# Expert outputs gated and scatter-added per token during the experts' stage, in place of gathers in the last stage

### Which function is being tuned?

```python
def reference(x, ...):
    x = x + _layernorm(_L0_attn_ref(_layernorm(x), ...))   # causal softmax attention, 16 heads of 16
    x = x + _layernorm(_L0_ffn_ref(_layernorm(x), ...))    # linear, with a pooled low-rank part
    x = x + _layernorm(_L1_attn_ref(_layernorm(x), ...))   # linear attention, 16 heads of 64, and an FFN
    return x + _layernorm(_L1_ffn_ref(_layernorm(x), ...)) # 8 experts, 2 a token

def _L1_ffn_ref(x, Wg, W1, b1, W2, b2):                    # n = 8192, d = 256, E = 8, K = 2, H = 1024
    cap = int(math.ceil(n * K / e * 1.05))
    xf = x.reshape(n, d)
    probs = jax.nn.softmax(xf @ Wg, axis=-1)
    topv, topi = jax.lax.top_k(probs, K)
    gates = topv / jnp.sum(topv, axis=-1, keepdims=True)
    eidx = topi.reshape(-1)
    oh = jax.nn.one_hot(eidx, e, dtype=jnp.int32)
    pos = jnp.sum(jnp.cumsum(oh, axis=0) * oh, axis=-1) - 1
    keep = pos < cap
    dest = jnp.where(keep, eidx * cap + pos, e * cap)
    buf = jnp.zeros((e * cap + 1, d)).at[dest].set(jnp.repeat(xf, K, axis=0))
    expert_in = buf[:e * cap].reshape(e, cap, d)
    h = jax.nn.gelu(jnp.einsum('ecd,edh->ech', expert_in, W1) + b1[:, None, :])
    y = jnp.einsum('ech,ehd->ecd', h, W2) + b2[:, None, :]
    gathered = concat(y.reshape(e * cap, d), zero row)[dest]
    w = (gates.reshape(-1) * keep)[:, None]
    return (gathered * w).reshape(n, K, d).sum(axis=1)
```

### What does the change do?

The slot's row in `rows_dram` grows by four columns (number of the token, two gates, first expert); empty slots carry a number past the last token and gates of zero. VectorE writes these columns in the linear layer, from an exponential of ScalarE's. In `experts` VectorE takes number and gate of each slot out of the loaded rows, GpSimd multiplies a group's outputs by the gates and adds each tile of 128 rows to the tokens' rows of `sums_dram` by an indirect transfer, one after the other, each waited for. `y_dram` with its stores is gone; the sums are cleared to zero in the softmax stage. SyncE loads six groups of the residual at the end of `experts`. `combine` loads one sum per token, four consecutive tokens to a partition, VectorE takes the statistics, GpSimd the power and the shift, ScalarE norms, VectorE adds the residual.

```diff
+NUMBER, GATES, FIRST = D, D + 1, D + 3
+RW = D + 4
+HELD = 6
...
+    rows_dram = nc.dram_tensor("expert_rows_scratch", (SLOTS, RW), F32).ap()
+
+    sums_dram = nc.dram_tensor("expert_sums_scratch", (N + P, D), F32).ap()
...
+def token_rows(dram):
+
+    return dram[0:N, :].rearrange("(g p j) d -> g p (j d)", p=P, j=G4)
...
                 def clear_rows(b):
                     sp.dma_start(zv[bass.ds(b, 1), :, :, :].rearrange("a p e d -> p (a e) d"),
-                                 zero[:, :].rearrange("p (a d) -> p a d", a=1).broadcast_to(
-                                     [P, SLOTS // P // B, D])).then_inc(zeroed, 16)
+                                 empty[:, :].rearrange("p (a d) -> p a d", a=1).broadcast_to(
+                                     [P, SLOTS // P // B, RW])).then_inc(zeroed, 16)
+                    sp.dma_start(of_batch(sv, b),
+                                 empty[:, 0:D].rearrange("p (a d) -> p a d", a=1).broadcast_to(
+                                     [P, TT, D])).then_inc(zeroed, 16)
...
+                def exp_gap(g):
+                    act.wait_ge(gap_ready, g + 1)
+                    nc.scalar.activation(ex_gap[:, :], gap[:, :], ACT.Exp).then_inc(ex_gap_ready, 1)
...
+                def gates(g, step):
+
+                    if step == 0:
+                        dve.wait_ge(ex_gap_ready, g + 1)
+                        dve.wait_ge(rows_ready, g + 1)
+                        route_chain.at = 11
+                        nc.vector.tensor_copy(rows[:, :, NUMBER], token[:, :])
+                        ins = nc.vector.tensor_scalar(total[:, :], ex_gap[:, :], 1.0, None, ALU.add)
+                    elif step == 1:
+                        route_chain.wait(dve, g)
+                        nc.vector.tensor_copy(rows[:, :, FIRST], which[:, 0, :])
+                        ins = nc.vector.reciprocal(rows[:, :, GATES], total[:, :])
+                    else:
+                        route_chain.wait(dve, g)
+                        nc.vector.tensor_scalar(token[:, :], token[:, :], float(G4 * P), None, ALU.add)
+                        ins = nc.vector.tensor_tensor(rows[:, :, GATES + 1], rows[:, :, GATES],
...
                     if 0 in tiles:
-                        if spaced:
-                            pool.wait_ge(rows_ready, g + 1)
+                        pool.wait_ge(rows_ready, g + 1)
                         pool.wait_ge(to_ready, g + 1)
...
                 last_norms(NGR - 1, 1)
-                scatter(NGR - 1, norm, range(G4), False)
+                keep_rows(NGR - 1, NGR - 1, units_last)
+                scatter(NGR - 1, range(G4), False)
...
+                        sp.sem_inc(begun, 1)
+                        sp.wait_ge(slots_known, i * NQ + q + 1)
+                        sp.sem_inc(begun, 1)
...
+                xv = token_rows(x3_dram)
+                for g in range(HELD):
+                    sp.dma_start(held[:, g, :, :].rearrange("p j d -> p (j d)"), xv[g]
+                                 ).then_inc(x3_held, 16)
+                sp.wait_ge(x3_held, 16 * HELD)
...
-                def store(i, q):
-                    e2, (t0, n) = q // NGR, GROUPS[q % NGR]
-                    for s in range(2):
-                        YU.wait_evacuated(act, i, 2 * q + s)
-                    act.dma_start(yv[bass.ds(i * 2 + e2, 1), :, t0:t0 + n, :].rearrange(
-                        "a p t d -> p (a t) d"), y[:, q % 2, 0:n, :]).then_inc(y_stored[q % 2], 16)
...
+            @block.gpsimd
+            def _(pool):
+                def turn(i, seq, more):
+                    for q in range(NQ):
+                        e2, (t0, n) = q // NGR, GROUPS[q % NGR]
+                        for s in range(2):
+                            YU.wait_evacuated(pool, i, 2 * q + s)
+                        pool.wait_ge(slots_known, i * NQ + q + 2)
+                        nc.gpsimd.tensor_tensor(
+                            y[:, q % 2, 0:n, :], y[:, q % 2, 0:n, :],
+                            gate[:, q % RING, 0:n].rearrange("p (j d) -> p j d", d=1).broadcast_to(
+                                [P, n, D]), ALU.mult).then_inc(gated, 1)
+                        pool.wait_ge(gated, i * NQ + q + 1)
+                        pool.sem_inc(begun, 1)
+                        for j in range(n):
+                            nc.gpsimd.indirect_dma_start(
+                                out=sums_dram,
+                                out_offset=bass.IndirectOffsetOnAxis(ap=number[:, q % RING, j:j + 1], axis=0),
+                                in_=y[:, q % 2, j, :], in_offset=None, bounds_check=N + P - 1,
+                                compute_op=ALU.add).then_inc(added, 16)
+
+                            pool.wait_ge(added, i * (2 * CT * 16) + (e2 * CT + t0 + j + 1) * 16)
+                            pool.sem_inc(begun, 1)
+                        pool.sem_inc(y_gone, 1)
+
+                turns(pool, turn)
...
+                def slots(i, q):
+
+                    e2, n = q // NGR, GROUPS[q % NGR][1]
+                    mine = expert[:, e2:e2 + 1]
+
+                    dve.wait_ge(y_gone, i * NQ + q + 1)
+                    nc.vector.tensor_scalar(number[:, q % RING, 0:n], rows[:, 0:n, NUMBER], 0.0, None,
+                                            ALU.add)
+                    nc.vector.scalar_tensor_tensor(out=halves[:, 0, 0:n], in0=rows[:, 0:n, FIRST],
+                                                   scalar=mine, in1=rows[:, 0:n, GATES],
+                                                   op0=ALU.is_equal, op1=ALU.mult)
+                    nc.vector.scalar_tensor_tensor(out=halves[:, 1, 0:n], in0=rows[:, 0:n, FIRST],
+                                                   scalar=mine, in1=rows[:, 0:n, GATES + 1],
+                                                   op0=ALU.not_equal, op1=ALU.mult
+                                                   ).then_inc(slot_step, 1)
+                    dve.wait_ge(slot_step, i * (NQ + 1) + q + 1)
+                    nc.vector.tensor_tensor(gate[:, q % RING, 0:n], halves[:, 0, 0:n], halves[:, 1, 0:n],
+                                            ALU.add).then_inc(slots_known, 1)
+
                 def finish(i, q):
                     e2, n = q // NGR, GROUPS[q % NGR][1]
 
-                    dve.wait_ge(y_stored[q % 2], i * (16 * NGR) + q // 2 * 16 + 16)
+
+                    dve.wait_ge(y_gone, i * NQ + q + RING - 1)
...
+                            if seq[k][0] == "T" and seq[k][2] == CD - 1:
+                                slots(i, seq[k][1])
...
+            @block.sync
+            def _(sp):
+
+                for g in range(NG):
+                    if g >= LOADS:
+                        sp.wait_ge(y_loaded[g % LOADS], 16 * (g // LOADS))
+                    sp.dma_start(flat(y[:, g, :, :]), sv[g]).then_inc(y_loaded[g % LOADS], 16)
+                    if g >= HELD:
+                        if g - HELD >= LNS:
+                            sp.wait_ge(x3_loaded[g % LNS], 16 * ((g - HELD) // LNS))
+                        sp.dma_start(flat(x3[:, g - HELD, :, :]), xv[g]
+                                     ).then_inc(x3_loaded[g % LNS], 16)
+
             @block.gpsimd
             def _(pool):
-                def gather(g):
-                    if g >= R:
-
-                        pool.wait_ge(out_ready, g - R + 1)
-                    for j in range(XG):
-                        t = g * XG + j
-                        for k, dst in enumerate((y1, y2)):
-                            nc.gpsimd.indirect_dma_start(
-                                out=dst[:, g % R, j, :], out_offset=None, in_=y_dram,
-                                in_offset=bass.IndirectOffsetOnAxis(ap=place[:, k, t:t + 1], axis=0)
-                            ).then_inc(gathered[g % R], 16)
-
-                gather(0)
-                gather(1)
                 for g in range(NG):
-                    if g + 2 < NG:
-                        gather(g + 2)
-                    ln.power(pool, 0, g)
-
-            @block.sync
-            def _(sp):
-                for g in range(NG):
-                    if g >= R:
-
-                        sp.wait_ge(stored[g % R], 16 * (g // R))
-                    sp.dma_start(x3[:, g % R, :, :], xv[g]).then_inc(x3_loaded[g % R], 16)
+                    lns[g % LNS].power(pool, 0, g // LNS)
 
             @block.scalar
             def _(act):
-                nc.scalar.activation(gap[:, :], gap[:, :], ACT.Exp).then_inc(exp_ready, 1)
+                def store(g):
+                    act.wait_ge(out_ready, g + 1)
+                    act.dma_start(ov[g], flat(y[:, g, :, :])).then_inc(stored, 16)
+
                 for g in range(NG):
-                    act.wait_ge(out_ready, g + 1)
-                    act.dma_start(ov[g], x3[:, g % R, :, :]).then_inc(stored[g % R], 16)
-                for s in stored:
-                    act.wait_ge(s, 16 * (NG // R))
+                    ln = lns[g % LNS]
```

(131 more changed lines are left out.)

100 lines of the change are left out of this document (51 added, 49 removed).

### Where does the old version spend its time?

One profiled execution on the slowest core, in us unless ns is written; L12 is line 12 of the kernel. 1 busy time (PEld: TensorE's weight loads), 2 busy tenths in 40 slices (PEclk: granted clock), 3 DMA queues, 4 the chain that ended last, 5 costly groups with the idle time before them and its releaser, 6 DMA issues. The chain is left out here.

```text
span 4761.6 us, 75292 instructions
## 1 busy us (share of the span) xinstructions
PE 4144.9 (87%) x26100; PEld 3059.6 (64%) x26100; DVE 2651.7 (56%) x7794; ACT 1876.6 (39%) x2968; POOL 1000.8 (21%) x1028
## 2 busy tenths in 40 slices
PE   5999999999974999999999999999997699999920
PEld 2344444444433777877777778877776698899920
DVE  4787788787843445554444455544444445455446
ACT  1566666566653333333333233333331323333300
POOL 3233334243323011111111111111111000000056
PEclk8899999898977999999999999999998899999965
DMA  4353343345302000000000000000000212112147
GB/s 72 69 90 66 60 78 80 53 69 88 68 19 72 1 19 19 19 19 15 13 15 11 10 15 14 13 13 10 12 8 8 91 64 65 61 61 66 43 134 159
DMA packets 174527, 221.54 MB, mean 47 GB/s; under 512 B 26860, under 2 KB 151755, under 8 KB 174144
## 3 DMA queue, kind: packets, MB, share of 16 engines
q1 hardware_dynamic: 135360, 163.41, 15.6%
q0 software_dynamic: 12288, 26.83, 2.3%
q10 hardware_dynamic: 26496, 26.22, 1.7%
HBM read 94.03 MB, written 77.73 MB: 36 GB/s over the span
## 5 line engine op out<-in xcount | busy, mean ns | idle before, releaser
L758 ACT ACTIVATE probs<-a_scores 128x1024 f32<-128x1024 f32 (+3 forms) x768 | 615.7, 812 | 383.5 <-PE a_scores L662 377.4
L919 DVE CUSTOM_DVE_ANT_0 a_scores<-a_scores,mask 128x384 f32<-128x384 f32 (+3 forms) x1024 | 481.4, 515 | 127.1 <-PE a_scores L648 119.9
L1846 DVE TENSOR_TENSOR l_a<-l_general,l_a 128x512 f32<-128x512 f32 x64 | 44.3, 692 | 737.1 <-PE l_general L1340 737.1
L662 PEld LDWEIGHTS a_scores<-q_st,k_st 50*128 50x128 f32 x1536 | 152.4, 195 | 414.5 <-issue 288.9
L662 PE MATMUL a_scores<-q_st,k_st 50*128 50x512 f32 (+3 forms) x1536 | 357.1, 463 | 34.7 <-issue 25.9
L922 DVE TENSOR_REDUCE mx<-a_scores 128x2 f32<-128x1024 f32 x256 | 311.2, 1224 | 120.8 <-PE a_scores L648 119.7
L231 POOL TENSOR_TENSOR l_ln_rstd<-l_ln_ve,minus_half 128x4 f32<-128x4 f32 x80 | 84.1, 1052 | 1308.9 <-DVE l_ln_ve L204 1308.7
L682 PE MATMUL a_out<-probs,v_aug 128*32 128x512 f32 (+3 forms) x3072 | 353.9, 535 | 3.3 <-POOL probs L851 3.2
L648 PE MATMUL a_scores<-k_st,q_st 48*128 48x512 f32 (+3 forms) x1536 | 311.9, 404 | 47.2 <-ACT probs L758 28.2
L2150 PE MATMUL e_out<-e_weights_hi,e_hT_lo 128*128 128x256 f32 x1088 | 304.1, 279 | 0.0
L2150 PE MATMUL e_out<-e_weights_lo,e_hT_hi 128*128 128x256 f32 x1088 | 304.0, 279 | 0.0
(11 more groups left out here) (232 smaller groups left out, 9470.9 us busy)
## 6 DMA issues: line engine op xcount, KB each, us to landing
q_st<-parts SPq DMA_DIRECT2D x192, 128.0 KB, 4.6
k_st<-parts SPq DMA_DIRECT2D x192, 128.0 KB, 6.6
expert_rows_scratch<-zero SPq DMA_DIRECT2D x8, 2176.0 KB, 12.9
e_weights<-in_L_ffn_W_dram SPq DMA_DIRECT2D x16, 1024.0 KB, 6.5
e_rows<-expert_rows_scratch SPq DMA_DIRECT2D x24, 384.0 KB, 3.3
expert_out_scratch<-e_y ACTq DMA_DIRECT2D x24, 384.0 KB, 2.5
x_in<-in_L_attn_x_dram SPq DMA_DIRECT2D x8, 1024.0 KB, 5.4
x_res<-in_L_attn_x_dram SPq DMA_DIRECT2D x8, 1024.0 KB, 5.3
```

The lines of the kernel that those rows point to most:

```text
L662: last = nc.tensor.matmul(psum_r[:, R.slot(u), h2, 0:w], k_st[rows, 2 * hg + pair, i * P:(i + 1) * P], q_st[rows, 2 * hg + pair, q0:q0 + w ...
L758: nc.scalar.activation(probs[:, k % 3, 2 * pair:2 * pair + 2, 0:w], psum_r[:, R.slot(u), :, 0:w], ACT.Exp).then_inc(R.evacuated[R.slot(u)], 1)
L919: last = nc.vector.tensor_tensor_reduce(s, s, mask[:, HALF - w:HALF], 1.0, LEAST, ALU.add, ALU.max, out[:, h2, :])
```

### What were the times without the change?

| what | value |
|---|---|
| median of 3 runs | 4776.01 us (4770.01 to 4785.22) |
| the profiled execution | 4763.35 us, span 4761.6 us |
| TensorE (PE) busy | 4144.9 us, 87% |
| VectorE (DVE) busy | 2651.7 us, 56% |
| ScalarE (ACT) busy | 1876.6 us, 39% |
| GpSimd (POOL) busy | 1000.8 us, 21% |
| TensorE's busy tenths, last 10 of 40 slices | 7 6 9 9 9 9 9 9 2 0 |
| GpSimd's busy tenths, last 10 of 40 slices | 0 0 0 0 0 0 0 0 5 6 |
| data moved | 221.54 MB |

### What happened to the run time?

Faster: a run takes 2.2% less time than it did.

The kernel takes 4663.86 us, the median of four runs (4659.47 to 4675.52), against 4773.01 us before (four runs, the three of the table above and one more, 4767.85 to 4785.22). The ratio is 0.9775, with a 95% interval of 0.9751 to 0.9799: 109 us, or 2.2%, faster.

The account below looks back on a forecast made before the run. The prediction took TensorE to bound the experts' stage and GpSimd's gathers and power the last stage. It summed 4776 - 116 (last stage) + 10 (last adds) + 10 (starts, scatter, clearing) = 4680 us, range 4640 to 4725.

Parts of the forecast that it names:

- The last stage takes about 88 us, 116 saved: Last stage: sixteen groups give 72 us, about 88 with first load, first group's chain and last store, from about 204.
- the estimate of 4.5 us a group: Last stage, VectorE: four statistics of 0.41 us, one addition of 1.23 us and seven short steps, about 4.5 us.
- GpSimd's gathers set the pace: Last stage before: GpSimd issues eight gathers of close to 1 us, then the power; a group takes 11.04 us.
- An adding scatter of 4.3 us with its issue, 4.9 with the gating, fits under 6.27 us a tile: Experts' stage, GpSimd: adding scatter 4.3 us, gating 0.6 us a tile; 136 tiles share 853 us, 6.27 each.
- Only the last group's adds show, about 10 us: End of the experts' stage: only the last group's adds show, about 10 us more than the store did.
- TensorE should not wait: Experts' stage: 4.9 us of GpSimd work a tile fit under 6.27, so TensorE should not wait.
- Later scatter, four starts, clearing: some 10 us: Four turn starts with row reloads awaiting gate steps, the later final scatter and clearing 8 MB more: some 10 us together.

### Why was the prediction right in its total, and which terms were off?

The forecast was 4680 us, with 4640 to 4725 as its range; 4663.86 us were measured. The main cause of the gain is the last stage, which fell from 205.1 to 73.1 us, because a group of 512 tokens takes 3.97 us in place of 11.04: GpSimd's eight gathers are gone, and so are most of VectorE's steps. The experts' stage gave back 29.5 us at its end and 12.8 us in TensorE's stream.

- "The last stage takes about 88 us, 116 saved": the direction held, the size was 16 us short. The seven short steps of a group's statistics overlap and take some 0.9 us together, where the estimate of 4.5 us a group, beside 2.9 us for the statistics and the addition, had left 1.6 us for them; VectorE's work is then 3.4 us a group, and the round through VectorE, GpSimd, ScalarE and VectorE, which sets the pace, serves two groups in 7.94 us. Sixteen groups of 3.97 us are 63.5 us in place of 72, and the two ends of the stage took 9.6 in place of 16. The loads of the sums landed in 7.7 us in the median and not in 3.8, but only the first lies on the chain.
- "GpSimd's gathers set the pace": true, but VectorE stood close behind. With plain loads in place of the gathers and the rest of the kernel as before, a group took 8.87 us and the kernel 4724.37 us. So the gathers alone were worth 54 us of the stage, and a further 78 us came from the weighting, the sum and the norm leaving VectorE. The prediction did not name this second wall; its sum came out because it priced what is left of a group.
- "An adding scatter of 4.3 us with its issue, 4.9 with the gating, fits under 6.27 us a tile": it fits, with less room than the sum had. An add takes 4.65 us a tile, and with the gating 15.7 us for three tiles, 5.2 each; outside the starts of the turns a tile is due every 5.5 us (34 in 187.5). A plain scatter in place of the add takes 3.31 us; with it the kernel took 4647.06 us. The Trainium skill, in "DMA: Bandwidth & Descriptors", section "Rules for kernel authors", says that an accumulating transfer reads its destination and writes it later, and that beside another access of the same bytes the earlier one's semaphore has to be waited for. The longer step agrees with a read ahead of the write; no run here let two adds overlap.
- "Only the last group's adds show, about 10 us": this step failed. 29.5 us showed. A turn's last two groups leave TensorE 8.55 us apart, GpSimd needs 15.7 us for a group of three tiles, and at TensorE's last matmul it has two groups before it. A mean of 6.27 us a tile says nothing of such a burst. With the adds left out the stretch between TensorE's end and the first load of the last stage fell from 33.1 to 2.5 us, and the kernel took 4632.45 us; with the gating alone left out it fell to 24.8 us.
- "TensorE should not wait": behind the starts of the turns it did not wait for the adds (750.0 us without them, 750.1 with them); at the start of the last turn its wait for the rows was 8.67 us with the adds and 5.83 without. But its stream took 846.7 us in place of 833.8. The cause is where the tiles lie in SBUF. Behind the hidden layer of each turn's first group, the four turns together took 735.3 us before and 750.1 after; with the instructions of after and the tiles at their places of before, all shifted by 16384 bytes, they took 735.3 again. Neither transfers nor gating matter there: 750.0 without the adds, 750.2 without the gating. The starts of the turns were 2 us shorter after than before, which leaves the 12.8.
- "Later scatter, four starts, clearing: some 10 us": the linear layer took 1.3 us more in the two profiles, 2231.2 to 2240.2 us in six with the change against 2229.9 and 2229.4 in two without it; the four starts cost nothing, and no cost of the clearing can be seen. The softmax stage was 13.6 us shorter in the profile after, but over eight profiles of these kernels it took from 1451.7 to 1491.3 us, and it went with TensorE's granted clock, taken as the mean of the stage over its two levels, in shares of full speed: length times clock is 1335 to 1342 us in all eight, 1338 both before (0.908) and after (0.917). At 0.908, too, the kernel with the change but without the gating took 1472.8 us, the kernel before 1473.5. So the 13.6 us go with the clock; why it was granted higher, and whether the change has a part in that, stays open. Without them the stretches of the two profiles add up to 88 us saved, where the forecast was 96 and the medians lie 109 apart. The total came so near to the forecast in part by luck: a last stage 16 us better and an end of the experts' stage 19.5 us worse than forecast nearly cancel.

### What carries over to other kernels?

When a slow engine is taken off a stage, look for the next one: the same stage with only its gathers made cheap took 8.87 us a group in place of 11.04, and the rest came from thinning out VectorE. Work that is hidden under another engine should be checked at the end of the stage, by the spacing of the last groups and not by the mean: GpSimd, at 5.2 us a tile under a mean of 6.27, still owed two groups when TensorE stopped. When a change adds or resizes tiles, compare the durations of matmuls that it doesn't touch, since their places move with it.

### What was not expected of the hardware?

- Where tiles lie in SBUF changed the pace of the same matmuls: 281 ns in the median and 11.06 us for the 96 output matmuls of an expert's first group at the old places (11.07 at those shifted by 16384 bytes), 284 ns and 11.68 us at the new ones. Which relation of the places does it was not tried.
- An adding scatter of 128 rows of 256 numbers costs GpSimd 1.56 us of issue, a plain one 0.97.
- GpSimd's power on 128x4 elements took 1.01 us or 2.0 us in turn in the last stage after. The timelines of GpSimd and of VectorE:

```profile
4603.15 1.01 POOL L252 TENSOR_TENSOR f_ln_rstd<-f_ln_ve,minus_half 128x4 f32<-128x4 f32 x1 [1.15 <-DVE f_ln_ve L225]
4604.24 1.19 POOL L256 TENSOR_TENSOR f_ln_shift<-f_ln_mean,f_ln_rstd 128x4 f32<-128x4 f32 x1
4607.66 2.00 POOL L252 TENSOR_TENSOR f_ln_rstd<-f_ln_ve,minus_half 128x4 f32<-128x4 f32 x1 [2.24 <-DVE f_ln_ve L225]
```

```profile
4604.14 1.22 DVE L2496 TENSOR_TENSOR f_y<-f_y,x_held 128x1024 f32<-128x1024 f32 x1 [1.07 <-ACT f_y L266]
...
4607.56 1.23 DVE L2496 TENSOR_TENSOR f_y<-f_y,x_held 128x1024 f32<-128x1024 f32 x1
```

The long one starts 0.1 us into VectorE's addition and ends 0.87 us after it (4608.79 to 4609.66), nearly the time of a power alone; the short one runs while VectorE is idle ahead of its addition. Behind the short power it is the shift that is long: 1.19 us, begun 0.1 us into the addition at 4604.14, where the others take 0.20. The Trainium skill, in "SBUF — State Buffer", section "Who interferes with whom", says that a VectorE instruction with two inputs in SBUF contends with a GpSimd instruction that reads SBUF. These rows agree, and 1 us of such waiting lies on the chain of every round of two groups, in the power or in the shift.
